# Attention and mixture-of-experts block on one core: two key turns one tile earlier, the low split of the values behind the last shared tile, one group of transposes behind sixteen more products

## The chip, the cores and the metric

One core of a Trainium2 chip runs the kernel. The metric is the device time of one execution in microseconds. Before the change the median of three runs is 770.95 us (770.71 to 771.51).

## What is computed

4096 tokens of 256 features (8 batches of 512) are normalised; the result xn goes through an attention against 1024 keys and values, and through a shared and eight routed feed-forward experts, and everything is added to the input.

```python
def _L0_attn_ref(q, k, v, scale_factor, dropout_p):
    step = s // 4
    scale = q[:, ::step].reshape(b, -1)
    qk = jnp.einsum('bsd,btd->bst', q, k)
    scaled_qk = qk * scale[:, None, :]
    softmax_qk = jax.nn.softmax(scaled_qk, axis=-1)
    return jnp.einsum('bst,btv->bsv', softmax_qk, v)
...
xn = _layernorm(x, axis=-1)
x = x + _L0_attn_ref(xn, k, v, ...) + _L0_ffn_ref(xn, Wfc_s, bfc_s, Wproj_s, bproj_s, Wr, Wfc, bfc, Wproj, bproj)
```

The feed-forward part is gelu(xn @ Wfc + bfc) @ Wproj + bproj, once with the shared weights for every token and once for each token's two best experts by the logits xn @ Wr, gated by a softmax over those two.

## The kernel before, in words

Every factor of a large product is split into two 16-bit parts, a high half (a cast, made on ACT) and a low half (the value less its high half, made on DVE); a product is three matmuls: high by high, high by low and low by high.

**Stages.** The tokens lie in 16 tiles of 256 (two halves of 128 each). The first stage takes tiles 0 to 7 through the shared expert and prepares tiles up to 8: normalise, split, transpose on PE, route, scatter the rows to their expert's slots. The second stage runs attention over 32 groups of 128 tokens, and beside it prepares the other tiles and splits and packs the routed experts' weights. Then come the routed steps, and last the shared expert for tiles 8 to 15.

**Order.** Each engine has one program, written out by hand, and runs it in order; engines meet in semaphores only. A wait at the head of an engine's program holds everything behind it.

**DVE in the first stage** is the loop over i from 1 to 7 at L1085. For tile i it computes the statistics of tile i+1 and the routing of tile i (front_a, L925), the low halves of the hidden layer (split_h, L1021, four banks), the normalised rows of tile i+1 (L973), their low half (split_x_lo, L976, the operation at L979), the copy of the transposed tile i+1 out of the accumulators (copy_xt, L923), the slots of tile i (L988 to L1004) and the two additions of tile i-1's shared result (evict_shared, L1024, the operation at L1029). At the end of some iterations stand one-time jobs: split_w1_lo (L1048, i = 1) makes the low half of the shared projection weights in two pieces; split_key_lo (L1073, i = 2 and 3) that of the two key halves; turn_keys (L1082, i = 4 to 7) transposes one quarter of the keys in blocks, into k_t; split_value_lo (L1077, i = 5) makes the low half of the values from v_stage, which lies in the buffer y_rows. Behind the loop stands scale_scores(0) (L1117), the scaling and row maximum of the first scores.

**The keys' way.** The split halves go out to memory (k_pass) and come back in four pieces (L494, in SP's iterations 4 and 5 for the two halves) in the shape that turn_keys reads: turns 0 and 1 read the first half, turns 2 and 3 the second. turn_keys waits for all four pieces of its half (s_k_in).

**PE in the first stage**: for tile 1, the products up (up_shared, L1393), half of tile 0's products down (down_first, L1471), rank(1) (L1376 to L1379), the transposes of tile 2 (tr1(2), at L1479, the operation at L1344), and the rest of tile 0's down products; down_first takes terms 0 and 1 for one half of the tile (16 matmuls) and, after a wait for both pieces of split_w1_lo (s_wlo), the third term for both halves (16 matmuls). From tile 2 on (L1486) an iteration is 48 products up, 24 down, rank, the transposes of tile i+1 (which wait for split_x_lo), 24 down, and the router. Behind the loop scores(0) (L1509, defined at L1496) waits for all four key turns (s_k_t), then come the down products of tile 7's halves, scores(1), and the attention loop.

**SP's queue.** SP issues DMAs in program order and stops at each wait. In its iteration 6 it issues load_job(2) (L499, L419), the third expert's weights into y_rows, after a wait for s_kv_lo to reach 3, that is for the two key splits and split_value_lo; behind it stand store_row(8) (L433) and load_job(3). The same count is waited for by the first products with the values (values, L1560).

Of the kernel before, what the change touches and what calls it, by code (L numbers as in the profile page):

```python
# [50 lines left out]
NA = 8  # L51
# [12 lines left out]
def moe_attention_block(nc, q, k, v, wfc_s, bfc_s, wproj_s, bproj_s, wr, wfc, bfc, wproj, bproj, out):  # L64
# [30 lines left out]
    with ctx:  # L95
# [816 lines left out]
        def _(dve):  # L912
# [8 lines left out]
            def copy_xt(i, bank=tr16):  # L921
                dve.wait_ge(s_tr, i + 1)
                ve.tensor_copy(x_t[:, i, :, :], bank[:, :].rearrange("p (c n) -> p c n", n=TILE)).then_inc(s_xt, 1)  # L923
# [57 lines left out]
            def slots_first(r, bank=misc):  # L981

                rpar = r % 2
                rb, _ = chain(dve, s_rb, r * RB)
                dve.wait_ge(s_rank, r + 1)
                if r >= 2:
                    dve.wait_ge(s_scat[rpar], 64 * (r // 2))
                rb(ve.tensor_tensor(mask_sum[:, :], mask_sum[:, :], mask[rpar][:, 0, :], ALU.add))  # L988
                rb(ve.tensor_tensor(slot_of[:, :, :], rk_ps(bank).rearrange("p (a e) -> p a e", a=SUB),
                                    region[:, :].unsqueeze(1).to_broadcast([P, SUB, EXPERTS]), ALU.add))  # L990

            def slots_rest(r):

                rpar = r % 2
                rb, rb_settle = chain(dve, s_rb, r * RB + 2)
                rb_settle()
                pos_r = pos_all[:, r * SUB * TOP:(r + 1) * SUB * TOP]
                rb(ve.tensor_tensor(mask_sum[:, :], mask_sum[:, :], mask[rpar][:, 1, :], ALU.add))
                rb(ve.tensor_tensor(picked[:, :, :, :], chosen[:, :, :, :],
                                    slot_of[:, :, :].unsqueeze(2).to_broadcast([P, SUB, TOP, EXPERTS]), ALU.mult))  # L1000
                rb_settle()
                rb(ve.tensor_reduce(pos_r, picked[:, :, :, :].rearrange("p a k e -> p (a k) e"), AX, ALU.add))
                rb_settle()
                rb(ve.tensor_copy(pos_i[rpar][:, :], pos_r))  # L1004

            def front_b(norm=None, split=None, route=None, bank=misc):

                if norm is not None:
                    normalize(norm)  # L1010
                if route is not None:
                    slots_first(route, bank)
                if split is not None:
                    split_x_lo(split)
                if route is not None:
                    slots_rest(route)

            def split_h(t, par, n=TILE, banks=range(BANKS)):
                for b in banks:
                    dve.wait_ge(s_hhi, BANKS * t + b + 1)  # L1020
                    ve.tensor_tensor(h_split[par][:, 1, 2 * b:2 * b + 2, 0:n], h32[:, 2 * b:2 * b + 2, 0:n],  # L1021
                                     h_split[par][:, 0, 2 * b:2 * b + 2, 0:n], ALU.subtract).then_inc(s_hlo, 1)

            def evict_shared(i, t, part=None):  # L1024

                for a in range(SUB) if part is None else (part,):
                    u = i * SUB + a
                    dve.wait_ge(s_mm2, 2 * t + a + 1)
                    ve.scalar_tensor_tensor(out=acc[:, u, :], in0=ps_y[a][:, :], scalar=1.0 / WS,  # L1029
                                            in1=acc[:, u, :], op0=ALU.mult, op1=ALU.add).then_inc(s_ev, 1)  # L1030
# [14 lines left out]
            def split_w1_lo(piece):  # L1045
                dve.wait_ge(s_whi, 1)
                at = piece * 1024
                ve.scalar_tensor_tensor(out=w_shared[1][:, 2048 + at:3072 + at], in0=w_stage[1][:, at:at + 1024], scalar=WS,  # L1048
                                        in1=w_shared[1][:, at:at + 1024], op0=ALU.mult, op1=ALU.subtract
                                        ).then_inc(s_wlo, 1)  # L1050
# [20 lines left out]
            def split_key_lo(h):  # L1071
                dve.wait_ge(s_kv_hi, 1 + h)
                ve.tensor_tensor(k_half(h, 1), k_rowwise(h), k_half(h, 0), ALU.subtract).then_inc(s_kv_lo, 1)  # L1073

            def split_value_lo():
                dve.wait_ge(s_kv_hi, 3)
                ve.tensor_tensor(v_split[:, 1, :, :], v_stage, v_split[:, 0, :, :], ALU.subtract).then_inc(s_kv_lo, 1)  # L1077

            def turn_keys(m):
                h, at = m // 2, 8 * (m % 2)  # L1080
                dve.wait_ge(s_k_in[h], 16 * QUADS)
                ve.transpose(k_t[:, :, m * TILE:(m + 1) * TILE].rearrange("p c (b t) -> p b c t", t=32),  # L1082
                             k_quad[h][:, at:at + 8, :].rearrange("p b (r c) -> p b c r", r=32)).then_inc(s_k_t, 1)

            for i in range(1, NA):  # L1085
                front_a(stat=i + 1, route=i)
                split_h(i, i % 2, banks=(0,))
                front_b(norm=i + 1)
                split_h(i, i % 2, banks=(1,))
                front_b(split=i + 1)  # L1090
                if i == 1:
                    split_w1_lo(0)
                    split_w1_lo(1)
                split_h(i, i % 2, banks=(2,))
                slots_first(i)
                copy_xt(i + 1)
                split_h(i, i % 2, banks=(3,))
                evict_shared(i - 1, i - 1, part=0)
                slots_rest(i)
                evict_shared(i - 1, i - 1, part=1)  # L1100
                if i >= 4:
                    turn_keys(i - 4)
                if i in (2, 3):
                    split_key_lo(i - 2)
                if i == 5:
                    split_value_lo()

            def scale_scores(u):
                par, b = u % 2, u // 4  # L1110
                dve.wait_ge(s_qk, u + 1)
                if u % 4 == 0:
                    dve.wait_ge(s_sc_in[b % 2], 16 * (b // 2 + 1))
                if u >= 2:
                    dve.wait_ge(s_pt, 2 * (u - 1))
                dve.nop(nofuse=True)
                ve.tensor_tensor_reduce(out=prob[par][:, :], in0=ps_h[:, par * KEYS:(par + 1) * KEYS], in1=scale_b[b % 2][:, :],  # L1117
                                        scale=1.0, scalar=-3.0e38, op0=ALU.mult, op1=ALU.max,
                                        accum_out=row_max[par][:, 0:1]).then_inc(s_mul, 1)
                dve.wait_ge(s_mul, u + 1)  # L1120
                ve.tensor_scalar(neg_max[par][:, :], row_max[par][:, :], -1.0, None, ALU.mult).then_inc(s_nm, 1)  # L1121
# [18 lines left out]
                                        in1=acc[:, u, :], op0=ALU.mult, op1=ALU.add).then_inc(s_fin, 1)  # L1140

            split_h(NA - 1, (NA - 1) % 2, banks=())
            scale_scores(0)
            evict_shared(NA - 1, NA - 1, part=0)
            scale_scores(1)
# [79 lines left out]
            for u in range(QT):  # L1226
                k, phase = u // 3, u % 3
                i = NA + 1 + k
# [104 lines left out]
        def _(pe):  # L1333
# [14 lines left out]
            def tr1(i):  # L1348
                pe.wait_ge(s_hl, 2 * i)
                if i:  # L1350
                    pe.wait_ge(s_xt, i)
                transpose_quads(x_split[i % 3]).then_inc(s_tr, 1)
# [16 lines left out]
            def rank(i, bank=misc):  # L1369
                par = i % 2  # L1370
                pe.wait_ge(s_ra, (i + 1) * RA)
                if i:
                    pe.wait_ge(s_rb, (i - 1) * RB + 3)
                for a in range(SUB):
                    o = rk_ps(bank)[:, a * EXPERTS:(a + 1) * EXPERTS]
                    mm(o, before[:, :], mask[par][:, a, :], start=True, stop=False)  # L1376
                    if a == 1:
                        mm(o, ones_h[:, :], mask[par][:, 0, :], start=False, stop=False)
                    ins = mm(o, ones_h[:, :], mask_sum[:, :], start=False, stop=True)  # L1379
                ins.then_inc(s_rank, 1)  # L1380
# [83 lines left out]
            def down_first(a, terms):  # L1464

                wv = w_shared[1][:, :].rearrange("p (h c n) -> p h c n", h=2, c=HC)
                pe.wait_ge(s_hlo, BANKS)
                for n in terms:
                    wl, xl = TERMS[n]
                    for c in range(HC):  # L1470
                        ins = mm(ps_y[a][:, :], h_split[0][:, xl, c, a * P:(a + 1) * P], wv[:, wl, c, :],  # L1471
                                 start=n == 0 and c == 0, stop=n == 2 and c == HC - 1)
                return ins
# [2 lines left out]
            pe.wait_ge(s_whi, 1)  # L1476
            down_first(0, (0, 1))
            rank(1)
            tr1(2)  # L1479
            down_first(1, (0, 1))  # L1480
            pe.wait_ge(s_wlo, 2)
            for a in range(SUB):
                down_first(a, (2,)).then_inc(s_mm2, 1)
# [171 lines left out]
```

## Time and profile before

| | |
|---|---|
| median of three runs | 770.95 us |
| the profiled execution, span from the first to the last instruction | 769.0 us |
| PE (matmuls) busy | 756.3 us, 98% |
| DVE busy | 470.6 us, 61% |
| ACT busy | 449.6 us, 58% |
| POOL busy | 231.6 us, 30% |
| mean granted TensorE clock | 1.000 |
| share of PE in the chain that ended last | 92% |

The profiled execution is known by its span alone; the runs' times take in 1.95 us more (770.95 less 769.0) around it. A share of busy time is an average over four stages, so the timelines of the first stage are read one by one.

### The profile page before, as it was taken

The numbers are of one execution on the slowest core, as the hardware profiler recorded it, in microseconds if no ns is written. First come the engines' busy times: TensorE is split into PE (matmuls) and PEld (weight loads), VectorE is DVE, ScalarE is ACT, GpSimd is POOL, SyncE is SP. The second block draws the span as 40 slices with busy tenths as digits, with TensorE's granted clock in tenths as the row PEclk, the third lists the DMA queues.
The fourth block names the chain that finished last, engine by engine and source line by source line (L and its number), as shares of the span: only waits on it lengthen the run. The fifth ranks groups of instructions, "written<-read, shape, count | busy, mean of one in ns | idle before, by whom it ended". The sixth has DMA issues, their size and how long they took to land.

```text
span 769.0 us, 21389 instructions
## 1 busy us (share of the span) xinstructions
PE 756.3 (98%) x6963; PEld 645.5 (84%) x6963; DVE 470.6 (61%) x1161; ACT 449.6 (58%) x863; POOL 231.6 (30%) x272
## 2 busy tenths in 40 slices
PE   7999999999999999999999999999999999999998
PEld 6899866777777778999899988888888888888887
DVE  5887858888887797454544544444344444336776
ACT  6666546666668775556556565455544455544452
POOL 2445426656566752012122121121211221220000
PEclk9999999999999999999999999999999999999999
DMA  9657222657575958655523558546465646304565
GB/s 307 213 184 168 86 83 85 228 185 254 186 235 179 354 202 291 171 165 135 160 69 69 172 147 226 172 132 204 123 192 152 177 138 198 97 29 151 159 205 152
DMA packets 109949, 131.29 MB, mean 171 GB/s; under 512 B 64496, under 2 KB 91472, under 8 KB 103488
## 3 DMA queue, kind: packets, MB, share of 16 engines
q1 hardware_dynamic: 84784, 108.30, 46.4%
q0 software_dynamic: 6480, 17.77, 6.3%
q10 hardware_dynamic: 18624, 4.46, 2.9%
q8 instruction: 32, 0.52, 0.3%
q14 instruction: 29, 0.24, 0.1%
HBM read 89.32 MB, written 41.18 MB: 170 GB/s over the span
## 4 chain that ended last, share of the span: by engine, by line
PE 92%; DVE 3%; issue 2%; ACT 1%; DMA 1%; POOL 1%; ACTq 0%; DVEq 0%; POOLq 0%
PE ps_v L1413 32%; PE ps_h L1393 31%; PE ps_v L1573 11%; PE ps_h L1509 11%; PE ps_t L1523 4%; DMA slots_x<-x_split,pos_i 1%; PE ps_t L1344 1%; DVE h_split L1021 1%; PE ps_v L1471 0%; ACT h L804 0%; PE ps_v L1420 0%; PE ps_v L1344 0%; POOL slots_x L712 0%; PE ps_h L1445 0%; DVE v_split L1077 0%
## 5 line engine op out<-in xcount | busy, mean ns | idle before, releaser
L1021 DVE TENSOR_TENSOR h_split<-h,h_split 128x512 f16<-128x512 f32 (+1 forms) x224 | 142.3, 642 | 157.8 <-ACT h_split L810 157.6
L804 ACT ACTIVATE h<-ps_h,b_fc 128x256 f32<-128x256 f32 (+1 forms) x320 | 126.0, 444 | 156.2 <-PE ps_h L1393 156.2
L1393 PE MATMUL ps_h<-x_t,w_split 128*128 128x256 f16 (+1 forms) x1920 | 193.3, 261 | 0.1
L1413 PE MATMUL ps_v<-w_stage,h_split 128*128 128x256 f16 x1704 | 192.6, 273 | 0.2 <-DVE h_split L1021 0.2
L1393 PEld LDWEIGHTS ps_h<-x_t,w_split 128*128 128x128 f16 x1920 | 170.4, 98 | 17.4 <-issue 0.4
L1413 PEld LDWEIGHTS ps_v<-w_stage,h_split 128*128 128x128 f16 x1704 | 166.3, 98 | 19.5 <-issue 0.4
L748 POOL DMA_INDIRECT tokens_y<-prob,to_i x71 | 73.5, 1035 | 325.5 <-DMA tokens_y<-prob,to_i 177.6
L810 ACT CAST h_split<-h 128x512 f16<-128x512 f32 (+1 forms) x224 | 130.7, 584 | 10.0
L1509 PE MATMUL ps_h<-k_t,x_t 128*128 128x512 f16 x384 | 88.1, 379 | 1.7 <-issue 1.7
L1573 PE MATMUL ps_v<-v_split,p_t 128*128 128x256 f16 x768 | 88.9, 272 | 0.0
L804 ACT ACTIVATE h<-ps_h,b_t 128x256 f32<-128x256 f32 x128 | 53.5, 468 | 57.2 <-PE ps_h L1393 55.3
L1393 PE MATMUL ps_h<-x_t,w_shared 128*128 128x256 f16 x756 | 85.5, 273 | 0.0
L1413 PE MATMUL ps_v<-w_shared,h_split 128*128 128x256 f16 x720 | 82.0, 273 | 0.0
L1573 PEld LDWEIGHTS ps_v<-v_split,p_t 128*128 128x128 f16 x768 | 73.6, 98 | 9.6
L1393 PEld LDWEIGHTS ps_h<-x_t,w_shared 128*128 128x128 f16 x756 | 73.5, 98 | 8.6
L1413 PEld LDWEIGHTS ps_v<-w_shared,h_split 128*128 128x128 f16 x720 | 70.2, 98 | 8.4
L712 POOL DMA_INDIRECT slots_x<-x_split,pos_i x64 | 65.3, 1021 | 27.5 <-issue 14.3
L852 ACT ACTIVATE prob<-prob,neg_max 128x1024 f32<-128x1024 f32 x32 | 36.8, 1149 | 59.0 <-DVE neg_max L1121 59.0
L1509 PEld LDWEIGHTS ps_h<-k_t,x_t 128*128 128x128 f16 x384 | 37.5, 98 | 40.1 <-issue 2.0
L1260 DVE SCALAR_TENSOR_TENSOR prob<-ps_v,b_pj 128x256 f32<-128x256 f32 x71 | 29.7, 419 | 54.0 <-PE ps_v L1413 53.9
L1117 DVE CUSTOM_DVE_ANT_0 prob<-ps_h,scale_b 128x1024 f32<-128x1024 f32 x32 | 39.1, 1221 | 20.2 <-PE ps_h L1509 20.1
L1223 DVE STREAM_TRANSPOSE x_t<-x_split 128x1024 f16<-128x1024 f16 (+1 forms) x40 | 44.8, 1119 | 0.3 <-DMA x_split<-slots_x 0.3
(162 smaller groups left out, 613.6 us busy)
## 6 DMA issues: line engine op xcount, KB each, us to landing
w_split<-wpack SPq DMA_DIRECT2D x17, 1024.0 KB, 5.7
w_stage<-wpack SPq DMA_DIRECT2D x17, 1024.0 KB, 5.3
wpack<-w_split SPq DMA_DIRECT2D x8, 1024.0 KB, 5.0
wpack<-h_split SPq DMA_DIRECT2D x8, 1024.0 KB, 5.0
y_rows<-tokens_y SPq DMA_DIRECT2D x32, 256.0 KB, 3.4
b_pj<-bias_e SPq DMA_DIRECT2D x40, 128.5 KB, 3.7
w_stage<-in_L_ffn_Wfc_dram SPq DMA_DIRECT2D x4, 1024.0 KB, 7.1
scale_b<-key_scale SPq DMA_DIRECT2D x8, 512.0 KB, 6.2
```

The source lines that it names most:

```text
L712: g.indirect_dma_start(slots_x, bass.IndirectOffsetOnAxis(ap=pos_i[par][:, c:c + 1], axis=0), x_split[i % 3][:, a, :], None).then_inc(s_sc ...
L748: g.indirect_dma_start(tokens_y, bass.IndirectOffsetOnAxis(ap=to_i[par][:, a:a + 1], axis=0), y_sb[par][:, a, :], None).then_inc(s_y_out, 16)
L804: ins = nc.scalar.activation(h32[:, hc, 0:n], ps_h[:, hc * TILE:hc * TILE + n], ACT.Gelu_apprx_tanh, bias=bias[:, hc:hc + 1], scale=1.0 / WS)
L810: nc.scalar.copy(h_split[par][:, 0, 2 * b:2 * b + 2, 0:n], h32[:, 2 * b:2 * b + 2, 0:n]).then_inc(s_hhi, 1)
L852: nc.scalar.activation(prob[par][:, :], prob[par][:, :], ACT.Exp, bias=neg_max[par][:, 0:1], accum_out=row_sum[par][:, 0:1]).then_inc(s_ex ...
L1021: ve.tensor_tensor(h_split[par][:, 1, 2 * b:2 * b + 2, 0:n], h32[:, 2 * b:2 * b + 2, 0:n], h_split[par][:, 0, 2 * b:2 * b + 2, 0:n], ALU.s ...
L1117: ve.tensor_tensor_reduce(out=prob[par][:, :], in0=ps_h[:, par * KEYS:(par + 1) * KEYS], in1=scale_b[b % 2][:, :], scale=1.0, scalar=-3.0e ...
L1223: ve.transpose(x_t[:, par, :, 0:n].rearrange("p c (b t) -> p b c t", t=32), x_quad[par][:, 0:n // 32, :].rearrange("p b (r c) -> p b c r", ...
L1393: ins = mm(ps_h[:, hc * TILE:hc * TILE + cols], wv[:, wl, c, hc * P:(hc + 1) * P], x[:, xl * DC + c, 0:cols], start=n == 0, stop=n == 3 * ...
L1413: ins = mm(ps_y[a][:, :], h_split[par][:, xl, c, a * P:(a + 1) * P], wv[:, wl, c, :], start=n == 0, stop=n == 3 * HC - 1)
L1509: ins = mm(ps_h[:, lo:lo + 512], x_t[:, i, ql * DC + c, par * P:(par + 1) * P], k_t[:, kl * DC + c, half * 512:(half + 1) * 512], start=n ...
L1573: ins = mm(ps_y[par][:, :], p_t[par][:, pl, c, :], v_split[:, vl, c, :], start=n == 0, stop=n == 3 * KC - 1)
```

## The change

Three edits. Key turn 2 moves from the end of DVE's iteration 6 to the end of iteration 5, and key turn 3 from iteration 7 to iteration 6. split_value_lo moves from the end of iteration 5 to a place behind the loop, in front of scale_scores(0) (the line that it replaces issued nothing, its list of banks being empty). On PE the transposes of tile 2 go behind the 16 products of down_first(1, (0, 1)), which stood behind them.

```diff
@@ DVE, end of the loop over i
-                if i >= 4:
-                    turn_keys(i - 4)
                 if i in (2, 3):
                     split_key_lo(i - 2)
-                if i == 5:
-                    split_value_lo()
+                if i in (4, 5):
+                    turn_keys(i - 4)
+                if i in (5, 6):
+                    turn_keys(i - 3)
@@ DVE, behind the loop
-            split_h(NA - 1, (NA - 1) % 2, banks=())
+            split_value_lo()
             scale_scores(0)
             evict_shared(NA - 1, NA - 1, part=0)
@@ PE, tile 1
             down_first(0, (0, 1))
             rank(1)
+            down_first(1, (0, 1))
             tr1(2)
-            down_first(1, (0, 1))
             pe.wait_ge(s_wlo, 2)
```

On PE, in tile 1's iteration (the first two rows are the end of rank(1), x_split the split rows of tile 2, h_split the hidden layer's halves; waits stand in brackets), before and now:

```order
 L1378 MATMUL ps_t<-mask,ones_h 128x8
 L1379 MATMUL ps_t<-mask_sum,ones_h 128x8
+L1471 MATMUL ps_v<-w_shared,h_split 128x256 [waits s_hlo]
+L1471 MATMUL ps_v<-w_shared,h_split 128x256 x15
 L1344 MATMUL ps_t<-ident_h,x_split 128x128 [waits s_xt,s_hl]
 L1344 MATMUL ps_t<-ident_h,x_split 128x128 x7
-L1471 MATMUL ps_v<-w_shared,h_split 128x256 [waits s_hlo]
-L1471 MATMUL ps_v<-w_shared,h_split 128x256 x15
 L1471 MATMUL ps_v<-w_shared,h_split 128x256 [waits s_hlo,s_wlo]
 L1471 MATMUL ps_v<-w_shared,h_split 128x256 x7
```

The 16 products that need only high weights now stand in front of the eight transposes, and the wait for s_wlo comes straight behind the transposes.

On DVE, from the end of iteration 5 into iteration 6 (prob0 and prob1 hold the two halves of the keys):

```order
 L1029 SCALAR_TENSOR_TENSOR acc<-ps_v,acc 128x256 [waits s_mm2]
 L1082 STREAM_TRANSPOSE k_t<-prob0 128x8x4x32 [waits s_k_in_even]
-L1077 TENSOR_TENSOR v_split<-y_rows,v_split 128x2048 [waits s_kv_hi]
+L1082 STREAM_TRANSPOSE k_t<-prob1 128x8x4x32 [waits s_k_in_odd]
 L932 BN_STATS stats<-acc 128x6
 L937 TENSOR_REDUCE logits<-ps_t 128x16 [waits s_logit]
```

The split of the values has gone from here, and a key turn, the first to read the second half of the keys, stands in its place. At the end of iteration 6 a turn of that half stands as before (now the last).

On DVE, from the end of iteration 7 into the first scaled scores:

```order
 L1029 SCALAR_TENSOR_TENSOR acc<-ps_v,acc 128x256 [waits s_mm2]
-L1082 STREAM_TRANSPOSE k_t<-prob1 128x8x4x32 [waits s_k_in_odd]
+L1077 TENSOR_TENSOR v_split<-y_rows,v_split 128x2048 [waits s_kv_hi]
 L1117 ISA prob0,row_max0<-ps_h,scale_b0 128x1024 [waits s_qk,s_sc_in_even]
 L1117 ISA row_max0 128x1
```

The last key turn has gone from here, and the split of the values stands between the addition of tile 6's second half and the first scaled scores. ACT, POOL and SP keep their programs.

## Rows read from the trace of the kernel before

**Rows 1.** All waits of PE over the span: total us, times, longest us.

```profile
PE ps_v L1420 <- POOL ends L684: 4.0, 1, 4.0
PE ps_t L1344 <- DVE x_split L979: 1.9, 2, 1.0
PE ps_h L1509 <- issue: 1.7, 1, 1.7
PE ps_h L1445 <- ACT x_t L824: 1.0, 1, 1.0
PE ps_v L1376 <- issue: 0.5, 1, 0.5
PE ps_v L1413 <- DVE h_split L1021: 0.2, 1, 0.2
```

**Rows 2.** Timeline of PE, 24 to 31.5 us: start, length, work [idle before <- releaser].

```profile
27.04 0.64 PE L1344 MATMUL ps_t<-ident_h,x_split 128*128 128x128 f16 x8 [0.90 <-DVE x_split L979]
27.51 3.71 PE L1471 MATMUL ps_v<-w_shared,h_split 128*128 128x256 f16 x32
```

**Rows 3.** Timeline of PE's weight loads, 27 to 31 us.

```profile
29.30 1.64 PEld L1471 LDWEIGHTS ps_v<-w_shared,h_split 128*128 128x128 f16 x16 [0.16 <-DVE w_shared L1048]
```

**Rows 4.** Timeline of DVE, 26 to 33 us.

```profile
26.28 0.70 DVE L979 TENSOR_TENSOR x_split<-xn,x_split 128x512 f16<-128x512 f32 x1 [0.27 <-ACT x_split L785]
26.90 2.35 DVE L1048 SCALAR_TENSOR_TENSOR w_shared<-w_stage,w_shared 128x1024 f16<-128x1024 f32 x2
...
29.92 0.68 DVE L923 COPY x_t<-ps_t 128x1024 f16<-128x1024 f16 x1
```

**Rows 5.** Timeline of PE, 82 to 120 us, around the transposes of tile 7.

```profile
85.43 0.64 PE L1344 MATMUL ps_t<-ident_h,x_split 128*128 128x128 f16 x8 [0.98 <-DVE x_split L979]
```

**Rows 6.** Timeline of DVE, 75 to 86 us.

```profile
76.66 1.23 DVE L1082 STREAM_TRANSPOSE k_t<-prob 128x1024 f16<-128x1024 f16 x1
77.82 2.25 DVE L1077 TENSOR_TENSOR v_split<-y_rows,v_split 128x2048 f16<-128x2048 f32 x1
79.99 0.41 DVE L932 BATCH_NORM_STATS2 stats<-acc 128x6 f32<-128x256 f32 x1
...
84.68 0.69 DVE L979 TENSOR_TENSOR x_split<-xn,x_split 128x512 f16<-128x512 f32 x1 [0.35 <-ACT x_split L785]
```

**Rows 7.** The line of the keys' way back (both halves), and time to landing of the eight DMAs.

```profile
L494 SPq DMA_DIRECT2D prob<-k_pass x8: 458/596/2627, 55.9 to 62.7; - x8
...
DMA to landing us min/median/max: 3.7/5.5/8.7
```

**Rows 8.** Timeline of PE, 97 to 105 us.

```profile
97.17 2.78 PE L1413 MATMUL ps_v<-w_shared,h_split 128*128 128x256 f16 x24
101.67 2.75 PE L1509 MATMUL ps_h<-k_t,x_t 128*128 128x512 f16 x12 [1.71 <-issue]
```

**Rows 9.** Timeline of DVE, 50 to 125 us, around the first scaled scores.

```profile
99.99 0.42 DVE L1029 SCALAR_TENSOR_TENSOR acc<-ps_v,acc 128x256 f32<-128x256 f32 x1 [0.27 <-PE ps_v L1413]
100.33 1.23 DVE L1082 STREAM_TRANSPOSE k_t<-prob 128x1024 f16<-128x1024 f16 x1
104.60 1.22 DVE L1117 CUSTOM_DVE_ANT_0 prob<-ps_h,scale_b 128x1024 f32<-128x1024 f32 x1 [3.04 <-PE ps_h L1509]
```

**Rows 10.** Timeline of POOL, 95 to 115 us.

```profile
98.67 0.96 POOL L712 DMA_INDIRECT slots_x<-x_split,pos_i  x1 [0.30 <-issue]
114.14 0.72 POOL L690 TENSOR_TENSOR rstd<-var_eps,neg_half 128x2 f32<-128x2 f32 x1 [14.52 <-DVE var_eps L957]
```

**Rows 11.** Timeline of SP, 0 to 160 us: load_job(2) and load_job(3).

```profile
84.13 0.40 SPq L419 DMA_DIRECT2D y_rows<-in_L_ffn_Wfc_dram  x1
...
98.75 0.40 SPq L419 DMA_DIRECT2D h<-in_L_ffn_Wfc_dram  x1
```

**Rows 12.** Timeline of ACT, 125 to 175 us: first use of load_job(2).

```profile
137.81 1.92 ACT L766 ACTIVATE y_rows<-y_rows 128x2048 f32<-128x2048 f32 x1
```

**Rows 13.** DMA issues by line: such loads into y_rows, KB each, us to landing.

```profile
y_rows<-in_L_ffn_Wfc_dram SPq DMA_DIRECT2D x2, 1024.0 KB, 6.1
```

## The prediction

> **What bounds the kernel now.** PE is busy for 98% of the span and makes up 92% of the chain that ended last, so the first view to read is the short list of PE's waits [rows 1]. The first entry, 4.0 us, is the start of the kernel, and the fourth, 1.0 us, is the first tile; the change comes after both. What is left within reach are three holes: two of the transposes for the low half of a tile (x_split), 1.9 us together, and one of the scores, 1.7 us. Behind the scores PE waits for 0.5 and 0.2 us and for nothing else. So whatever PE gains in the first stage should reach the end, as every later piece of work waits for PE or for something that itself follows from PE's work. The timelines then tell which instruction ends each hole.
>
> The hole at tile 2: the transposes start at 27.04 after 0.90 idle [rows 2], when DVE's low half has ended (26.28 + 0.70 = 26.98) [rows 4]. The hole at tile 7: they start at 85.43 after 0.98 idle [rows 5], and the low half ends at 84.68 + 0.69 = 85.37 [rows 6]. The hole at the scores: they start at 101.67 after 1.71 idle, PE having ended tile 6's products at 97.17 + 2.78 = 99.95 [rows 8]. The view names no releaser ("issue"), but the last key turn on DVE, for which scores(0) waits, ends at 100.33 + 1.23 = 101.56 [rows 9]. Three edits, three holes; each must be asked what is late next.
>
> **Key turn 2 in place of the values' split (tile 7).** DVE runs its program in order, so the length of what stands between iterations 5 and 6 delays everything of iteration 6. In the trace the split holds DVE from 77.82 to 79.99, 2.17 us from start to next start; a turn takes 77.82 - 76.66 = 1.16 [rows 6]. Iteration 6 begins 2.17 - 1.16 = 1.01 earlier. From 79.99 to the low half DVE is nearly without a gap, and the one idle mark before it, 0.35, is the round trip to ACT for the high half, which follows the same rows. So the low half ends at 85.37 - 1.01 = 84.36; PE saw the old one 0.06 later, and would see the new one at 84.42. PE becomes free at 85.43 - 0.98 = 84.45. The whole 0.98 goes, by a margin of 0.03; if a link of 0.1 lengthens, 0.1 of it stays.
>
> The new place adds a wait: turn 2 needs the second half of the keys back from memory, and behind it in DVE's program stands all of iteration 6. The eight DMAs of that way were issued between 55.9 and 62.7 and took at most 8.7 to land [rows 7], so the last landed by 71.4, 6.4 us before DVE comes to turn 2 at 77.82. I cost the wait at nothing. At the end of iteration 6 a turn stands as before, so iteration 7 keeps its distance and moves as a whole by the 0.98.
>
> **The values' split in front of the first scaled scores.** The last key turn now ends an iteration earlier, and scores(0) can start as soon as PE has finished tile 6: 1.71 us earlier. What is late next is DVE: it does the addition of tile 6's second half and then the split, and only then the scaling. In old times the split would start at 100.33, where the turn stood, and let the next start at 100.33 + 2.17 = 102.50. The scores end for DVE 104.60 - 101.67 = 2.93 after they start [rows 8, 9]; starting at 99.96 they are ready at 102.89. The split is done 0.39 before. DVE used to sit idle 3.04 there [rows 9], and that idle time is the cover that costs the split nothing; without it, it would cost its 2.17. So 1.71 goes from PE and is not given back at the scaling.
>
> The split is what s_kv_lo counts third, and SP waits for it before load_job(2). That load goes from 84.13 [rows 11] to about 101.6 (102.50 less 0.98), and store_row(8) and load_job(3), which stand behind it (the latter issued at 98.75 before), go to about 102. ACT first reads the load at 137.81 [rows 12], in new times about 135.1, which leaves 33 us; such a load takes 6.1 [rows 13], and twice that if the two run abreast is still 12. The first products with the values come behind the first probabilities, long after the split. I cost all of this at nothing.
>
> **The transposes of tile 2.** Here the answer is different. The 16 products do fill the hole: at 111 ns each (3.71 less a tail of 0.17, over 32 [rows 2]) they take 1.77, from 26.14 to 27.9. The transposes, 27.51 - 27.04 = 0.47, then end at about 28.4. But the next 16 products need both pieces of the low projection weights, and DVE makes those from 26.90 to 29.25 [rows 4], whatever PE does. In the trace the weight loads of that group already wait 0.16 for them and start at 29.30 [rows 3]. So the hole moves from in front of the transposes to behind them, about 0.9 long again. The two ends of this price are a gain of 0.90, if the wait is not real, and a loss of the restart, as the products no longer run on from earlier ones: 29.30 plus 16 times 0.111 plus the tail of 0.17 gives 31.25 against 31.22 before, so 0.03. Rows 3 show the wait, so I take the loss, 0.03. The later transposes hold nothing up: DVE copies them at 29.92 [rows 4], 1.5 us after their new end.
>
> **The sum.** 0.98 + 1.71 - 0.03 = 2.66. The profiled execution would go from a span of 769.0 to 766.3; its 1.95 us around the span are untouched, so the median goes from 770.95 to 768.29, **768.3 us**, or 0.35% less. About 0.2%, 1.5 us, is what a measurement of this kernel can tell from no change.
>
> **Rivals.**
> 1. POOL holds the values' split. POOL's last scatter before it ends at 98.67 + 0.96 = 99.63 and its next work comes after 14.52 idle [rows 10]; with the 0.98 of tile 7 taken off, POOL ends at 98.65 and the split starts at 99.35, so as it stands they miss each other by 0.7. If the scatter slid onto the split and held it for one descriptor instruction, 0.96, then 0.96 - 0.39 = 0.57 would come out behind the scores: 768.9. (The Trainium skill, "SBUF — State Buffer", "Who interferes with whom", says that a VectorE instruction with two SBUF inputs and a GpSimd instruction that reads SBUF exclude each other, and the second waits until the first is done. The split has two such inputs; no row here shows it beside a scatter.) Chance 0.03.
> 2. Tile 7's hole stays, because another link than DVE holds the low half, say ACT's high half waiting for an earlier scatter to land. Only 1.71 - 0.03 is gained: 769.3. Against it, the idle mark of 0.35 is no longer than ACT's own part. Chance 0.06.
> 3. The weights' low half is not what held the second group at tile 2, and that edit gains 0.90 as well: 767.4. Against it [rows 3]. Chance 0.04.
> 4. The gain is given back later: something in the attention or routed stage keeps its own time, and PE gets a new hole of some 2.7 there: 770.9. Against it, PE has almost no wait after the scores, so that any such path would have to lie hidden just behind PE; for it, load_job(2) and load_job(3) now run together and late. Chance 0.08.
> 5. On the other side, slower: the keys come back late, and turn 2 stops DVE at the head of iteration 6. Every us of landing after 77.82 is a us on tile 7's low half. The gain is used up when the landing comes at 77.82 + 2.66 = 80.5, and from 82.0 on the kernel is measurably slower. If the four pieces landed one behind another, 5.5 each from 62.7 on, that would be 84.7: 6.9 - 2.66 = 4.2 more, 775.2. Against it, a longest landing of 8.7 where it takes 17.8 to undo the gain. Chance 0.02.
>
> **How the numbers follow.** The forecast, both late holes closed and the early one only moved, has 0.77; by itself it spans 767.9 to 768.8 (a few tenths of a link that stays in either hole, and 0.3 of spread as the runs of before show it). Rivals 1 and 2 lie above it, up to 769.3. The range 767.6 to 769.4 takes these in and leaves out rivals 3, 4 and 5, 0.14 together. Faster by over 0.2% means below 769.4: the forecast and rivals 1 to 3 make 0.90, less 0.02 for rival 2, which lies at that edge: 0.88. Within 0.2%: rival 4 and those 0.02, 0.10. Slower: rival 5, 0.02.
>
> **What would show it.** In PE's list of waits the 1.7 of the scores is gone, and of the wait for x_split at most 0.1 is left; instead a wait for the low weights (L1471, from DVE L1048) of about 0.9 stands at 28.4 to 29.3. On DVE turn 2 follows turn 1 without idle time, tile 7's low half ends near 84.4, the split runs from about 99.3 to 101.5, and the first scaled scores start near 101.9 with an idle mark of 0.3 to 0.4. SP issues load_job(2) near 101.6. The prediction is wrong if DVE stands idle before the second turn, if a hole of over 0.3 is left at tile 7 or at the scaling, if no wait shows at 29.3, or if PE has a new hole behind 130 us.

## The result, and the profile after

The changed kernel takes 767.61 us (median of five, 767.11 to 768.83) against 770.9 (five, 769.99 to 771.51): ratio 0.996, 95% interval 0.9948 to 0.9972, 2 to 4 us less. The forecast was 768.3. Run once more beside three experiments it took 767.66 against 770.46, 2.8 less (2 to 4 by its interval). The two gains differ by 0.5 us, which is within these intervals.

PE's waits in the profile of the change, to be held against [rows 1] (us in total, times, longest):

```profile
PE ps_v L1420 <- POOL ends L684: 4.0, 1, 4.0
PE ps_v L1471 <- DVE w_shared L1048: 1.0, 1, 1.0
PE ps_h L1445 <- ACT x_t L824: 0.6, 1, 0.6
PE ps_v L1376 <- issue: 0.5, 1, 0.5
PE ps_h L1393 <- DVE x_t L1223: 0.4, 1, 0.4
```

The 1.7 of the scores and the 1.9 of x_split are gone; 1.0 of waiting for the low projection weights has come, and 0.4 late in the program, which no edit asked for. The timeline of PE in the change, tile 2 first, then from the transposes of tile 7 to the first scores (start, length, work [idle before]), answers to [rows 2], [rows 5] and [rows 8]:

```profile
26.70 0.17 PE L1379 MATMUL ps_t<-mask_sum,ones_h 128*128 128x8 f16 x1
26.72 1.91 PE L1471 MATMUL ps_v<-w_shared,h_split 128*128 128x256 f16 x16
28.47 0.61 PE L1344 MATMUL ps_t<-ident_h,x_split 128*128 128x128 f16 x8
30.04 1.92 PE L1471 MATMUL ps_v<-w_shared,h_split 128*128 128x256 f16 x16 [0.96 <-DVE w_shared L1048]
31.79 0.35 PE L1365 MATMUL ps_t<-wr_s,x_t 128*128 128x16 f16 x8
...
85.01 0.17 PE L1379 MATMUL ps_t<-mask_sum,ones_h 128*128 128x8 f16 x1
85.10 0.64 PE L1344 MATMUL ps_t<-ident_h,x_split 128*128 128x128 f16 x8
...
88.19 0.35 PE L1365 MATMUL ps_t<-wr_s,x_t 128*128 128x16 f16 x8
...
96.84 2.78 PE L1413 MATMUL ps_v<-w_shared,h_split 128*128 128x256 f16 x24
99.46 2.75 PE L1509 MATMUL ps_h<-k_t,x_t 128*128 128x512 f16 x12
```

DVE in the same stretch, which answers to [rows 6] and [rows 9]:

```profile
77.39 2.36 DVE L1082 STREAM_TRANSPOSE k_t<-prob 128x1024 f16<-128x1024 f16 x2
79.68 0.38 DVE L932 BATCH_NORM_STATS2 stats<-acc 128x6 f32<-128x256 f32 x1
...
84.34 0.70 DVE L979 TENSOR_TENSOR x_split<-xn,x_split 128x512 f16<-128x512 f32 x1 [0.35 <-ACT x_split L785]
...
99.66 0.42 DVE L1029 SCALAR_TENSOR_TENSOR acc<-ps_v,acc 128x256 f32<-128x256 f32 x1 [0.26 <-PE ps_v L1413]
100.00 2.28 DVE L1077 TENSOR_TENSOR v_split<-y_rows,v_split 128x2048 f16<-128x2048 f32 x1
102.39 1.23 DVE L1117 CUSTOM_DVE_ANT_0 prob<-ps_h,scale_b 128x1024 f32<-128x1024 f32 x1
```

The two turns run without idle time between them, and the split fits between the addition and the scaling.

**Where the time went.** Starts in different runs can't be compared as they stand: tile 1's router (the L1365 row in front of its products) starts at 18.69 in the profile of before and at 19.41 in that of the change, 0.72 later, although no instruction in front of it differs. So I take distances between starts of the same rows; router(i) stands for the start of tile i's router on PE (L1365), scores(0) for that of the first scores. These rows, with 31.79, 88.19 and 99.46 above and 101.67 in [rows 8], give the table (the first five are of the kernel before, the others of the change; the rows of 765.77 and 764.04 are the last addition):

```profile
18.69 0.34 PE L1365 MATMUL ps_t<-wr_s,x_t 128*128 128x16 f16 x8
31.06 0.35 PE L1365 MATMUL ps_t<-wr_s,x_t 128*128 128x16 f16 x8
76.12 0.35 PE L1365 MATMUL ps_t<-wr_s,x_t 128*128 128x16 f16 x8
88.53 0.35 PE L1365 MATMUL ps_t<-wr_s,x_t 128*128 128x16 f16 x8
765.77 0.42 DVE acc L1029
...
19.41 0.34 PE L1365 MATMUL ps_t<-wr_s,x_t 128*128 128x16 f16 x8
76.85 0.35 PE L1365 MATMUL ps_t<-wr_s,x_t 128*128 128x16 f16 x8
764.04 0.42 DVE acc L1029
```

| from start to start, us | before | change | difference |
|---|---|---|---|
| router(1) to router(2) (tile 2's hole) | 12.37 | 12.38 | +0.01 |
| router(6) to router(7) (tile 7's hole) | 12.41 | 11.34 | -1.07 |
| router(7) to scores(0) | 13.14 | 11.27 | -1.87 |
| scores(0) to the last addition | 664.10 | 664.58 | +0.48 |

The iterations between, which have no hole, are 11.26 or 11.27 in both. The three holes give 2.93. The profiled execution of the change gains less than that over its whole span (767.2 against 769.0): the 0.72 of its start and 0.48 behind the scores are lost again, and it is the slowest of the five (768.83; the others 767.11 to 767.63). Most of the 0.48 is one hole in front of the first routed products:

```profile
298.10 2.14 PE L1393 MATMUL ps_h<-x_t,w_split 128*128 128x256 f16 x18 [0.45 <-DVE x_t L1223]
```

### The profile page after: what moved, and what is told of

It reads as the page before. It is cut to its first block, busy times and chain, and to the rows that moved or that the text cites. A ratio compares the mean times of both kernels' runs of the same rounds, so it can differ in the third digit from the quotient of the medians.

```text
span 767.2 us, 21389 instructions
## 1 busy us (share of the span) xinstructions
PE 756.9 (99%) x6963; PEld 645.6 (84%) x6963; DVE 470.5 (61%) x1161; ACT 449.5 (59%) x863; POOL 230.4 (30%) x272
## 3 DMA queue, kind: packets, MB, share of 16 engines
q10 hardware_dynamic: 18624, 4.46, 2.9%
## 4 chain that ended last, share of the span: by engine, by line
PE 93%; DVE 3%; DMA 2%; SPq 1%; issue 1%; ACT 0%; POOL 0%; DVEq 0%; POOLq 0%; ACTq 0%
PE ps_v L1413 35%; PE ps_h L1393 34%; PE ps_v L1573 10%; PE ps_h L1509 10%; PE ps_t L1523 3%; DMA b_both<-in_L_ffn_bproj_dram 1%; DMA x_split<-slots_x 1%; PE ps_v L1344 0%; DVE h_split L1021 0%; PE ps_t L1344 0%; DVE w_shared L1048 0%; PE ps_v L1471 0%; ACT x_split L785 0%; PE ps_v L1365 0%; DVE tab_e L1160 0%
```

## Experiments

Two theories. Mine: DVE's place in its program ends each hole, the two key turns and the values' split carry the whole gain, and the PE edit carries none. The rival: the PE edit covers its hole, and brings the 0.6 us by which the first medians (3.3 apart) exceed the 2.66 of the forecast. Unless the text says otherwise, each experiment is compared with the kernel before, run beside it on the same chip.

**The PE edit alone.**

```diff
             rank(1)
-            tr1(2)
             down_first(1, (0, 1))
+            tr1(2)
```

> The kernel before with the PE edit alone (transposes of tile 2 behind the 16 products). The theory (the low projection weights end the second group, whatever PE does): the hole moves from in front of the transposes to in front of the third-term products, 0.9 to 1.0 us there, and the start of tile 1's router stays where it was relative to rank(1), 5.08 us behind its last matmul; time as before, within 0.3 us. The rival (this edit brings the part of the gain that the prediction lacked, some 0.6 us, by covering the hole): 770.0 to 770.3, and the router 0.6 to 0.9 us nearer to rank(1).

770.48 against 770.82, ratio 0.9997 (0.9989 to 1.0006): nothing. The profile has the hole in its new place,

```profile
29.56 1.92 PE L1471 MATMUL ps_v<-w_shared,h_split 128*128 128x256 f16 x16 [0.96 <-DVE w_shared L1048]
```

and router(1) to router(2) is 12.39, as before. The rival falls.

**The DVE edits alone**: the change with its PE edit undone (the diff above, reversed).

> The change without its PE edit: key turns and values' split alone. The theory: the whole gain, 2.7 to 3.0 us below the kernel before; the hole of 0.90 at tile 2's transposes is there, those of tile 7 and of the scores are gone. The rival (the PE edit carries 0.6 to 0.9 of it): only 2.0 to 2.4 us below.

767.84 against 770.82, 3.0 less (ratio 0.9963, 0.995 to 0.9976). From start to start 12.38, 11.34 and 11.26, the distances of the change. The whole gain is here.

**The values' split alone.**

```diff
                 if i >= 4:
                     turn_keys(i - 4)
...
-                if i == 5:
-                    split_value_lo()
...
-            split_h(NA - 1, (NA - 1) % 2, banks=())
+            split_value_lo()
             scale_scores(0)
```

> The kernel before with the values' split alone moved behind the loop; the four key turns stay at iterations 4 to 7. The theory: iteration 6 on DVE begins 2.17 us earlier, the hole at tile 7 goes (1.06 us counted from matmul start to matmul start), the hole at the scores stays at about 1.7 idle, and the split, now behind the last turn, still ends before the first scores (0.3 to 0.9 us to spare): 1.0 to 1.1 us below the kernel before. A rival (the split then comes too late for the scaling): its excess, up to 0.5 us, comes off that. Another (tile 7's hole hangs on ACT): no gain.

769.29 against 770.82, 1.5 less (0.9983, 0.9974 to 0.9992). Router(6) to router(7) is 11.26, 1.15 less than before, router(7) to scores(0) stays at 13.14. So tile 7's hole was worth 1.15 in all, and the split could move without the turns. The median beats that, and the 1.0 to 1.1 that were expected, by 0.4; its interval, 0.6 to 2.0 us, takes in 1.15, and what made the 0.4 was not traced.

**The key turns alone.**

```diff
-                if i >= 4:
-                    turn_keys(i - 4)
                 if i in (2, 3):
                     split_key_lo(i - 2)
+                if i in (4, 5):
+                    turn_keys(i - 4)
+                if i in (5, 6):
+                    turn_keys(i - 3)
                 if i == 5:
                     split_value_lo()
```

> The kernel before with the key turns alone moved; the values' split stays in iteration 5, behind two turns. The theory: iteration 6 begins 1.16 us later, so the hole at tile 7 grows from 0.98 to 2.1 idle, and the hole at the scores goes (1.88 from start to start): 0.7 us below the kernel before. The rival (the later low half of tile 7 is caught up elsewhere on PE): up to 1.9 us below.

A miss: 771.67 against 770.82 (1.0006, 0.9998 to 1.0015), and not 0.7 below. Router(7) to scores(0) is 11.27 as expected, but router(6) to router(7) is 15.22 where 13.6 was due. In PE's timeline the hole is as long as foreseen, and behind it the same instructions take longer:

```profile
86.58 1.04 PE L1346 MATMUL ps_t<-ident_h,x_split 128*128 128x128 f16 x8 [2.28 <-DVE x_split L979]
87.41 3.93 PE L1415 MATMUL ps_v<-w_shared,h_split 128*128 128x256 f16 x24
```

1.04 for 0.64 and 3.93 for 2.78. The view by stretches (length, busy time and count of PE, PEld, DVE, ACT, POOL, then the granted clock, DMA share, GB/s) shows the clock:

```profile
84.00:86.00 2.00, 0.29 (x7) 0.19 (x5) 1.65 (x5) 1.02 (x3) 1.21 (x5) 1.00 0.00 1
86.00:88.00 2.00, 1.43 (x11) 1.30 (x12) 1.38 (x5) 1.94 (x6) 1.51 (x2) 0.58 0.83 170
88.00:90.00 2.00, 2.00 (x13) 1.43 (x11) 1.90 (x6) 0.49 (x1) 1.57 (x2) 0.56 1.02 414
90.00:92.00 2.00, 2.00 (x27) 1.82 (x25) 0.84 (x4) 0.00 (x0) 0.35 (x1) 1.00 0.57 213
```

The granted clock fell to about half, the lower of its two levels (1.2 and 2.4 GHz), in the hole of 2.28. Of the twelve runs the three with a mean clock of 1.000 took 769.61 to 769.93, one with 0.999 took 770.63, and the eight with 0.997 or 0.998 took 770.97 to 772.36.

**The key turns alone, the hole filled.** To see whether the clock is the cause, PE is kept at work in the hole, with products that nothing reads.

```diff
                 rank(i)
+                if i == NA - 2:
+                    pe.wait_ge(s_xt, i + 1)
+                    for n in range(24):
+                        mm(ps_t[:, 0:P], ident_h[:, :], ident_h[:, :], start=True, stop=True)
                 tr1(i + 1)
```

> The kernel with the key turns alone moved (the values' split still in iteration 5), and 24 matmuls of 128 columns on the identity, whose results nothing reads, in front of the transposes of tile 7, where PE was idle for 2.28 us. The theory (that kernel came out slower than the kernel before because the granted clock fell to 0.56 to 0.58 behind the long hole, and nothing else): the fillers take 1.3 us of the hole, the clock stays at 1.00, router to router over iteration 6 is 13.5 to 13.7 and not 15.2, and the time is 0.5 to 0.9 below the kernel before, 1.2 to 1.9 below that of the turns alone. The rival (the extra loss has another cause, DVE or a transfer): as with the turns alone, 771 to 772, or longer by the fillers.

769.88 against 770.54 (0.9991, 0.9982 to 1.0): 0.7 below the kernel before, its eleven runs within 769.50 to 770.54, as the three runs of the turns alone that kept the clock. Router(6) to router(7) is 13.72, the granted clock reads 1.00 throughout 84 to 92 us, and behind the hole the durations are the old ones:

```profile
84.58 1.50 PE L1495 MATMUL ps_t<-ident_h 128*128 128x128 f16 x24
87.01 0.64 PE L1346 MATMUL ps_t<-ident_h,x_split 128*128 128x128 f16 x8 [0.93 <-DVE x_split L979]
87.49 2.78 PE L1415 MATMUL ps_v<-w_shared,h_split 128*128 128x256 f16 x24
```

So the clock made the unforeseen loss of the turns alone: 1.5 us from router to router (15.22 less 13.72).

**How near was the keys' landing?** The second half's turns one more iteration early:

```diff
                 if i in (4, 5):
                     turn_keys(i - 4)
-                if i in (5, 6):
-                    turn_keys(i - 3)
+                if i in (4, 5):
+                    turn_keys(i - 2)
```

> The change with key turn 2 at the end of iteration 4 and key turn 3 at the end of iteration 5 (the second half's turns one more iteration early). The theory (a turn in front of its landing stops DVE and all that stands behind it): DVE would come to turn 2 at about 66.5, and the keys' second half has landed somewhere between 66.5 and 71.4 (the last DMA issued at about 63 and the slowest of the eight took 8.7): DVE idle in front of the turn by 0.5 to 4.9 us, tile 6's low half later by that and by the turn's own 1.16, of which PE's 0.9 to 1.0 of slack there takes a part: 1 to 5 us above the change. The rival (the landing is early and the wait was never near): the turn's 1.16 alone, hidden by that slack, within 0.4 us of the change.

772.79 against 770.54 (1.0024, 1.0013 to 1.0035), some 5 us above the change, the upper end of what was expected. DVE stops in front of the turn:

```profile
65.57 1.24 DVE L1082 STREAM_TRANSPOSE k_t<-prob 128x1024 f16<-128x1024 f16 x1
70.38 1.25 DVE L1082 STREAM_TRANSPOSE k_t<-prob 128x1024 f16<-128x1024 f16 x1 [3.58 <-DMA prob<-k_pass]
```

The keys are back by 70.38. In the change DVE comes to the turn at 77.39 + 1.16 = 78.55, some 8 us later; one iteration earlier the same wait costs 3.58 on DVE, router(5) to router(6) grows from 11.27 to 16.58, and PE's hole there, 2.61 of idle time, is followed by a granted clock of 0.50 (78 to 80 us). In the two of ten runs with a mean clock of 1.000 the time is 770.65, so some 2 us of the 5 go with the clock. This is rival 5 as a mechanism, priced one iteration earlier.

**How much cover has the values' split?** The same subtraction once more in front of it, into a free buffer:

```diff
+            dve.wait_ge(s_kv_hi, 3)
+            ve.tensor_tensor(p_t[0][:, :, :, :].rearrange("p h c n -> p (h c n)").rearrange("p (k d) -> p k d", k=KC),
+                             v_stage, v_split[:, 0, :, :], ALU.subtract)
             split_value_lo()
             scale_scores(0)
```

> The change, and in front of the values' split the same subtraction once more, into a buffer that is free then (2.17 us of DVE, its result unused). The theory (the split is hidden behind the first scores, by 0.2 us): the first scaled scores come 1.9 to 2.1 us later; PE's next need of them is scores(2), three groups on, and the probabilities' transposes, so 1.9 to 2.1 us is the upper end; as PE waits for the first probabilities only after tile 7's products (7.8 us later, where the scaling and the exponential take 4) the loss may be hidden too. If the place was tight, 1.5 us or more above the change; if DVE had slack there, within 0.4 of it.

767.91 against 767.66 for the change beside it, with ranges that overlap: no loss that can be told. The first scaling starts 4.94 behind scores(0) and no longer 2.93,

```profile
101.69 2.29 DVE L1077 TENSOR_TENSOR v_split<-y_rows,v_split 128x2048 f16<-128x2048 f32 x1
103.89 1.22 DVE L1117 CUSTOM_DVE_ANT_0 prob<-ps_h,scale_b 128x1024 f32<-128x1024 f32 x1
```

and scores(0) to the last addition is 664.63, with 664.58 and 664.74 in the two profiles of the change. DVE has 2 us more to give there: PE asks for the first probabilities only behind tile 7's products, at 109.37 in this profile, 5.48 after the scaling starts.

**The change again**, on one chip with three of the experiments: the doubled split above, and below the half waits on top of the change and the routing ahead of normalising.

> The change itself, beside the next three on one chip. Expected 2.7 to 3.3 us below the kernel before by either theory; the theory gives 2.94 as the sum of the two holes counted from matmul start to matmul start (1.06 and 1.88), the rival 2.66 plus 0.6 from tile 2. It is also asked whether the late start (0.7 us by 24 us) and the hole of 0.45 in the routed stage, which the profile of the change shows, come again.

767.66 against 770.46, ratio 0.996 (0.9947 to 0.9974). From start to start 12.39, 11.34, 11.26 and 664.74. The late start did not come again (router(1) at 18.75), the hole in front of the routed products did (0.43).

**A wait for half the weights.** If the second group waits for DVE's two pieces, its first half need not wait for both (the third argument of down_first, new here, is the part of the hidden layer that it takes):

```diff
-            pe.wait_ge(s_wlo, 2)
-            for a in range(SUB):
-                down_first(a, (2,)).then_inc(s_mm2, 1)
+            pe.wait_ge(s_wlo, 1)
+            for a in range(SUB):
+                down_first(a, (2,), range(HC // 2))
+            pe.wait_ge(s_wlo, 2)
+            for a in range(SUB):
+                down_first(a, (2,), range(HC // 2, HC)).then_inc(s_mm2, 1)
```

> The change, and in tile 1 the third-term products in two halves: the four chunks of the first piece of the low projection weights after a wait for that piece alone, for both halves of the tile, then the other four after the second piece. The theory (the second group waits for DVE's low weights): 8 products of 0.11 us run while the second piece is made, the hole at tile 2 goes, 1.0 us from start to start, so 0.9 to 1.1 us below the change. The rival (something else holds PE there): no gain over the change.

A miss in size: 767.04 against 770.46 (0.9955, 0.9942 to 0.9969), 0.6 below the change beside it, where 0.9 to 1.1 were expected and the ranges of the two overlap; from router(1) to router(2) 11.98, so 0.4 is gained and not 1.0. The products no longer wait, but the router does:

```profile
28.05 2.17 PE L1471 MATMUL ps_v<-w_shared,h_split 128*128 128x256 f16 x16
30.52 0.36 PE L1365 MATMUL ps_t<-wr_s,x_t 128*128 128x16 f16 x8 [0.31 <-DVE x_t L923]
```

DVE copies tile 2 in program order, behind the weights and one bank of the hidden layer. The wait for the weights was real, but taking it away gives 0.4 only: the next wait keeps the other 0.7 of the hole (11.98 against 11.27).

**The same on the kernel before**, with the transposes still in front.

> The kernel before with the two half waits in tile 1 and nothing else (the transposes still in front of the 16 products). The theory (both waits of tile 2 stand one behind the other, and covering one shows the other): the transposes still wait 0.90 for the low half, the 16 products then run until the second piece is ready, so nothing is gained: router to router over tile 1's iteration stays at 12.37 to 12.39, time as before within 0.4 us. The rival (half waits are worth something by themselves): 0.4 us or more below, 12.0 from router to router as with the change.

770.56 against 770.54: nothing; 12.33 from router to router. By the distances the half waits are worth 0.4 on top of the PE edit, and each alone next to nothing (12.33 and 12.39 against 12.37).

**The copy ahead of the bank**, on top of the half waits:

```diff
                 if i == 1:
                     split_w1_lo(0)
                     split_w1_lo(1)
+                    copy_xt(2)
                 split_h(i, i % 2, banks=(2,))
                 slots_first(i)
-                copy_xt(i + 1)
+                if i > 1:
+                    copy_xt(i + 1)
```

> The change with the two half waits, and on DVE the copy of the transposed tile 2 in front of the third bank of tile 1's low hidden layer instead of behind it. The theory (of the hole's 1.1, the half waits gave 0.4 and the copy, which ended behind the products, held the router by 0.31 idle): the copy ends 0.7 us earlier, router to router over tile 1's iteration goes from 11.98 to between 11.3 and 11.6; time 0.4 to 0.7 below the half waits alone, 0.8 to 1.1 below the change. The rival (the low hidden layer is then late for PE): a new wait of PE for L1021 in tile 1 and no gain.

A miss: 767.43 against 770.54 (0.9955, 0.9942 to 0.9969), and 12.07 from router to router where 11.3 to 11.6 were expected. The router waits for two things, and the other one, the slots of tile 1, now comes last:

```profile
30.70 0.34 PE L1367 MATMUL ps_t<-wr_s,x_t 128*128 128x16 f16 x8 [0.40 <-DVE slot_of L989]
```

**Routing ahead of normalising**, in the first round of attention, on top of the half waits:

```diff
-                if phase == 0 and i < SHARED:
+                if phase == 0 and 0 < u and i < SHARED:
                     front_b(norm=i)
...
                     front_a(route=i - 1, bank=side[u % 2])
+                if u == 0:
+                    front_b(norm=i)
```

> The change with the two half waits, and in the first round of attention DVE routes tile 8 before it normalises tile 9. The theory (the hole of 0.50 in front of rank(8) hangs on the mask that DVE makes behind the two normalising operations, 0.66 us): the hole goes and the time is 0.5 to 0.7 us below that of the half waits alone, 1.5 to 1.8 below the change. The rival (the mask waits for PE's router or for the low half of tile 9): no gain, or the later low half of tile 9 costs up to 0.7 us.

A miss in time: 767.79 against 770.46 (0.996, 0.9946 to 0.9974), not below the 767.04 of the half waits alone. The hole of 0.50 is gone, and one of 0.49 has come twenty us later:

```profile
136.26 0.18 PE L1378 MATMUL ps_v<-mask,before 128*128 128x8 f16 x1 [0.49 <-DVE acc L1139]
```

DVE reaches that addition late, behind two normalising operations (below) that wait for POOL's deviations, and POOL is not earlier for PE's being earlier: its weight split starts 43.71 behind router(7), as with the half waits alone (43.68). The gain was given back at the next place that keeps its own time.

## Why the prediction was right

The sign and the mechanism held, and of the size most: 767.61 lies 0.7 below the forecast of 768.3. That the range held is in part luck: 767.61 lies 0.01 above its lower bound of 767.6, and below the 767.9 to 768.8 that the forecast spans by itself. The 2.93 of the three holes alone would give 768.0, and nothing in the profiles explains the other 0.4 of the first medians, which are 3.3 apart; in the second comparison they are 2.8 apart. By its time alone the result lies nearer to rival 3 (767.4), and only the two runs that part the PE edit from the DVE edits put that rival out. By the prediction's steps:

- **Tile 7.** Iteration 6 begins as soon as the two turns have run, 2.29 us after the first (79.68 less 77.39), where it was 3.33; the low half ends at 85.04, and the transposes start 0.06 later. Forecast 0.98 gained; measured 1.07, out of 1.15 that the split alone showed to be there. The term was undersized: a hole was taken as the idle time that the profile prints, but that is counted from the modelled end of the matmul before, and where PE runs on without a hole, the next row starts 0.17 ahead of that end (27.51 against 27.04 + 0.64 in [rows 2]). What the hole costs is the distance from start to start. The forecast margin of 0.03 was counted with that tail too, and so 0.08 stayed in the hole.
- **The scores.** Forecast 1.71, measured 1.87: the same 0.17, and nothing given back. The step that the split would cost its 2.17 without the idle time of 3.04 failed: its cover reaches further than that idle mark, as the doubled split shows. The forecast 0.39 to spare in front of the scaling was 0.11 (the split ends at 102.28, the scaling starts at 102.39, without the idle mark that was foreseen), because the scores start the tail's 0.17 earlier and the split ran 2.28; it did not matter.
- **Tile 2.** Forecast a loss of 0.03, measured 0.01: the hole moved from 27 to 29 us and kept its size.
- **The sum.** 2.66 forecast, 2.93 in the profiles, 2.8 to 3.3 in the medians. The mis-sized term is the tail, twice 0.17, less the 0.08. The 1.95 us around the span, which stood in for the difference between a run's time and its profile, joins two executions: in every run that lists both, the difference is 1.52 to 1.69. It drops out of the sum, as it is added on both sides.
- **The rivals.** POOL's last scatter ended at 99.29 and the split started at 100.00, 0.7 apart as worked out, so what they do to each other was not seen. SP issued load_job(2) at 102.35, and ACT took it up at 135.60 without a wait. Rival 5 needs the turns one iteration earlier. Rival 4 happened in small, and with it one of the signs that were to speak against the prediction, a new hole of PE behind 130 us: 0.45 at 298 us in the change and 0.43 in its second profile, in front of the routed products.

**Open.** That last hole stands in both profiles of the change, in that of the doubled split (0.5) and of the turns alone (0.44), smaller in two others (0.2), and not in that of the DVE edits alone nor with the half waits on top of the change, where PE is as early. It tends to go with the time that SP takes to issue the eight loads of the first slots (L548): it is there in all five profiles with 5.39 to 5.71 us, in none of the six with 4.46 to 4.92, and in one of the three between, so these loads are a likely cause and not a shown one. Whether an earlier PE makes it likelier was not settled. Nor was it tried why the start differs: router(1) lies between 18.14 and 19.41 in the fourteen profiles, with the same instructions before it.

## What to carry to other kernels

Price a hole on TensorE by the distance between starts of the instructions around it, against the same distance in a neighbouring iteration: that gives its whole worth, and what is left of it afterwards. Ask of each hole what is late next, and test it by moving one piece at a time: one edit here only moved its hole, and three that closed a wait met the next one (0.31, 0.40 and 0.49 us of idle time). In this kernel DVE's one-time job belonged where PE had the longest way to go before it asked for the result, not where its input was ready, and a half-done move cost more than its own length: the turns alone put 1.16 into DVE's iteration and 2.81 on PE's (15.22 less 12.41).

## What the runs showed of the hardware

```profile
131.34 2.13 POOL L698 TENSOR_TENSOR w_split<-w_stage,w_split 128x1024 f16<-128x1024 f32 x1
...
131.40 2.55 DVE L973 TENSOR_SCALAR xn<-acc,mean_var,rstd 128x256 f32<-128x256 f32 x2 [0.32 <-POOL rstd L690]
```

POOL ends at 133.47 and DVE at 133.95. The Trainium skill, "SBUF — State Buffer", "Who interferes with whom", says that a tensor_scalar of VectorE, as these are, can run in a mode that takes both port pairs, one of them shared with GpSimd, and that the second to come is blocked until the first has ended; the trace agrees: DVE ends 0.48 behind POOL, which is about one of its two operations. PE's list of waits shows none for it in the change; to take it away was not tried.
